# First expert layer of a macaron block as three float32r products, and both high parts by ScalarE

### What does this kernel compute?

```python
def reference_core(x):
    x = x + 0.5 * ffn(layernorm(x))          # top-1 of 8 experts, capacity 1280 rows each
    x = x + attn(layernorm(x))
    x = x + 0.5 * ffn(layernorm(x))

# ffn, after routing: buf is [8 experts, 1280 rows, 128]
hdn  = relu(einsum('ecd,edf->ecf', buf, w1) + b1)     # 128 -> 512: the layer that the change touches
eout = einsum('ecf,efd->ecd', hdn, w2) + b2           # 512 -> 128
out  = gathered(eout) * top_prob * keep

# attn: q, k with rotary positions, 16 heads
scores = einsum('bhqd,bhkd->bhqk', q, k) * scale
attn   = softmax(scores);  out = einsum('bhqk,bhkd->bhqd', attn, v) @ w_out.T + residual
```

### Which lines change?

The first layer becomes three float32r products in one PSUM group: high weights by high rows, low weights by high rows, high weights by low rows. ScalarE's copy out of PSUM now rounds to the high part of the rows (`qh[:, 0]`); VectorE makes the low part as PSUM minus high part (`qh[:, 1]`), and both parts of an expert's `w1` (into `ql`), one expert ahead. These tiles are otherwise idle outside attention. The weights of the first two experts of a stage are loaded ahead of that stage, and the others' `w1` and `w2` between the first and the second chunk of rows. In attention, ScalarE makes the high part of q too, between its copy of tile 1 and its exponentials of tile 2; VectorE no longer does. Two semaphores that only one of the two expert stages uses are made for that one alone.

```diff
...
                 self.out = s("ex_out")
                 self.oid = s("ex_oid")
                 self.kept = s("ex_kept")
-                self.xrow = s("xrow")
+                self.xrow = s("xrow") if r else None
 
         ffn = [Ffn(0, RESID, y_d), Ffn(1, RW, out_d)]
 
...
         a_cos = sem("a_cos")
         a_sin = sem("a_sin")
         a_sum = sem("a_sum")
-        a_high = [sem("a_high0"), sem("a_high1")]
+        a_high = sem("a_high")
         a_low = sem("a_low")
         a_s = sem("a_s")
         a_max = sem("a_max")
...
                 for dst, src in later[n:n + 1]:
                     sp.dma_start(dst, src).then_inc(s_load, 16)
 
+            def weights(f, e):
+                sp.dma_start(w1s[:, e % 2, :], w1_d[:, e * FF:(e + 1) * FF]).then_inc(f.w1[e % 2], 16)
+                sp.dma_start(w2s[:, e % 2, :, :], w2_d[:, e * FF:(e + 1) * FF].rearrange(
+                    "p (c d) -> p c d", d=D)).then_inc(f.w2[e % 2], 16)
+
             def ffn_dma(f, scattered, zeroed=None):
 
+                for e in range(2) if f.width == RESID else ():
+                    weights(f, e)
                 for par, k in scattered:
                     sp.wait_ge(f.scat[par], 16 * GT * k)
                 for i in range(EXP // 2):
...
                                          ).then_inc(f.rows[par][c], 16)
 
                         rows(0)
-                        sp.dma_start(w1s[:, par, :], w1_d[:, bass.ds(e * FF, FF)]).then_inc(f.w1[par], 16)
+                        if e >= 2:
+                            weights(f, e)
                         rows(1)
-                        sp.dma_start(w2s[:, par, :, :], w2_d[:, bass.ds(e * FF, FF)].rearrange(
-                            "p (c d) -> p c d", d=D)).then_inc(f.w2[par], 16)
                         rows(2)
                         if zeroed:
                             zero(zeroed.slots[bass.ds(e * CAP, CAP), :], 2, CAP, s_zeroed[1])
...
                 c, b = n % PAIRS, n // PAIRS
                 if n + 1 < STEPS:
                     swap(n + 1)
+                if n in (2, 3):
+                    weights(ffn[1], n - 2)
                 if c == 0 and b < BATCH - 1:
 
                     load_y(b + 1)
...
 
                 def low(z):
 
-                    pool.wait_ge(a_high[z], n + 1)
+                    pool.wait_ge(a_high, n * 2 + (z + 1))
                     g.tensor_tensor(ql[:, par, z, :], qk[:, z, :], qh[:, par, z, :].bitcast(F32), ALU.subtract
                                     ).then_inc(a_low, 1)
 
...
                             k = (par * len(CHUNKS) + c) % 2
 
                             act.wait_ge(f.tr, q + 1)
-                            act.copy(xT[:, k, 0:w * P], ps[:, k, 0:w * P]).then_inc(f.trc, 1)
+                            act.copy(qh[:, 0, k, 0:w * P], ps[:, k, 0:w * P]).then_inc(f.trc, 1)
                             for h in range(0, FC, 2):
 
                                 act.wait_ge(f.h, q * FC + (h + 1))
...
                 act.wait_ge(a_up, n * 2 + (z + 1))
                 act.copy(rope_t[:, z, :], ps[:, M_BANK, :]).then_inc(a_raw, 1)
 
-            def high(n):
+            def high(n, z):
 
                 if n >= 2:
                     act.wait_ge(a_s, n * 4 - 4)
-                act.wait_ge(a_sum, n * 2 + 2)
-                act.copy(qh[:, n % 2, 1, :], qk[:, 1, :]).then_inc(a_high[1], 1)
+                act.wait_ge(a_sum, n * 2 + (z + 1))
+                act.copy(qh[:, n % 2, z, :], qk[:, z, :]).then_inc(a_high, 1)
 
             def exps(n, par, v):
 
...
                     exps_of_logits(ffn[1], b - 1)
 
                 evac(n, par, 1)
+                if n + 1 < STEPS:
+                    high(n + 1, 0)
                 exps(n, par, 2)
 
                 if n + 1 < STEPS:
-                    high(n + 1)
+                    high(n + 1, 1)
                 exps(n, par, 3)
                 evac(n, par, 2)
                 if c == 2 and route:
...
             l_out_v(0, S_BANK + 3)
             for z in range(2):
                 raw(0, z)
-            high(0)
+            for z in range(2):
+                high(0, z)
             for n in range(STEPS):
                 pair(n)
             evac(STEPS - 1, 1, GT - 1)
...
                     pe.wait_ge(f.hs, q * 2 + 2)
                     pe.wait_ge(f.hv, q * 2 + 2)
 
-                    pe.wait_ge(f.trc, q + 1)
+                    pe.wait_ge(f.trl, q + 1)
                     for h in range(FC):
-                        pe.matmul(ps[:, 2 + h, 0:w * P], w1s[:, par, h * P:(h + 1) * P], xT[:, k, 0:w * P],
-                                  start=True, stop=True).then_inc(f.h, 1)
+                        for t, (part, low) in enumerate(((0, 0), (1, 0), (0, 1))):
+                            last = pe.matmul(ps[:, 2 + h, 0:w * P], ql[:, par, part, h * P:(h + 1) * P],
+                                             qh[:, low, k, 0:w * P], start=(t == 0), stop=(t == 2))
+                        last.then_inc(f.h, 1)
 
                 def rows(q, par, c):
                     t0, w = CHUNKS[c]
...
                             rows(i * n + (c - 2), (c - 2) // len(CHUNKS), (c - 2) % len(CHUNKS))
                         if c < n:
                             if c % len(CHUNKS) == 0:
-                                pe.wait_ge(f.w1[par], i * 16 + 16)
+                                pe.wait_ge(f.w1_split, (i * 2 + par) * 2 + 2)
                             hidden(q, par, c % len(CHUNKS))
 
             def l_turn(n, bank):
...
 
                 dve.sem_inc(f.kept, 2)
                 dve.sem_inc(f.out, 2 * len(CHUNKS))
+
+                def split(e):
+
+                    if e >= 2:
+                        dve.wait_ge(f.h, (e - 1) * len(CHUNKS) * FC)
+                    dve.wait_ge(f.w1[e % 2], e // 2 * 16 + 16)
+                    V.tensor_copy(ql[:, e % 2, 0, :], w1s[:, e % 2, :]).then_inc(f.w1_split, 1)
+                    dve.wait_ge(f.w1_split, e * 2 + 1)
+                    V.tensor_tensor(ql[:, e % 2, 1, :], w1s[:, e % 2, :], ql[:, e % 2, 0, :].bitcast(F32), ALU.subtract
+                                    ).then_inc(f.w1_split, 1)
+
+                def lows(q, w):
+
+                    dve.wait_ge(f.trc, q + 1)
+                    V.tensor_tensor(qh[:, 1, q % 2, 0:w * P], ps[:, q % 2, 0:w * P],
+                                    qh[:, 0, q % 2, 0:w * P].bitcast(F32), ALU.subtract).then_inc(f.trl, 1)
+
+                for e in range(2):
+                    split(e)
                 for i in range(EXP // 2):
                     n = 2 * len(CHUNKS)
 
...
                         last.then_inc(f.out, 1)
 
                     for c in range(n + 2):
+                        if c < n:
+                            lows(i * n + c, CHUNKS[c % len(CHUNKS)][1])
                         if c >= 2:
                             rows(c - 2)
                         if c < n:
...
                                 nc.vector.tensor_scalar(hid[c % 2][:, h, 0:w * P], ps[:, 2 + h, 0:w * P],
                                                         b1[:, bass.ds((i * 2 + par) * FC + h, 1)], 0.0,
                                                         ALU.add, ALU.max).then_inc(f.hv, 1)
+                            if cc == len(CHUNKS) - 1 and 2 <= i * 2 + par + 1 < EXP:
+                                split(i * 2 + par + 1)
 
 
             def l_add(n):
...
                 dve.wait_ge(a_s, n * 4 + (v + 1))
                 nc.vector.tensor_reduce(negmax[:, v % 2, :], ps[:, S_BANK + v % 2 * 2:S_BANK + v % 2 * 2 + 2, :], AX,
                                         ALU.max, negate=True).then_inc(a_max, 1)
-
-            def high(n):
-
-                if n >= 2:
-                    dve.wait_ge(a_s, n * 4 - 4)
-                dve.wait_ge(a_sum, n * 2 + 1)
-                nc.vector.tensor_copy(qh[:, n % 2, 0, :], qk[:, 0, :]).then_inc(a_high[0], 1)
 
             def evac(n, par, v):
 
...
                 evac(n, par, 1)
                 if n >= 1:
                     add_out(n - 1, (n - 1) // PAIRS)
-                if n + 1 < STEPS:
-                    high(n + 1)
 
                 maxima(n, 3)
                 if c == 0 and route:
...
             l_out(0, S_BANK + 2)
             l_plus(0)
             dve.sem_inc(a_add, 2)
-            high(0)
             for n in range(STEPS):
                 pair(n)
             recip(STEPS - 1, 1)
```

More of the change, by code:

```diff
@@ L193, in __init__ @@
                 self.routed = s("routed")
-                self.slot = s("slot")
+                self.slot = s("slot") if r else None
                 self.scat = [s(f"scat{k}") for k in range(RING if r == 0 else RB)]
@@ L201, in __init__ @@
                 self.trc = s("ex_trc")
+                self.trl = s("ex_trl")
+                self.w1_split = s("ex_w1_split")
                 self.h = s("ex_h")
```

### Where does the old version spend its time?

How to read it: one execution, slowest core, us unless ns; L and a number is a source line. 1 busy time by engine, 2 the same in 40 slices (tenths; PEclk the granted TensorE clock), 3 DMA queues, 4 the chain that set the end, 5 groups by cost and what they waited for, 6 DMA issues and landing times.

```text
span 2442.3 us, 45830 instructions
## 1 busy us (share of the span) xinstructions
PE 2218.8 (91%) x16032; PEld 1559.9 (64%) x16032; DVE 1651.6 (68%) x3188; ACT 1502.2 (62%) x3593; POOL 1720.0 (70%) x1702
## 2 busy tenths in 40 slices
PE   4499669999999999999999999999999999996896
PEld 4367446666666666666666666666666666664675
DVE  7434347777777777777777777777777777774343
ACT  4222247777777777776767676767676767674221
POOL 5735457777777878787877787878787878774344
PEclk9999879999999999999999999999999999998898
DMA  8254211111211111212121212121212121210431
GB/s 260 99 186 159 75 57 41 56 52 45 62 44 61 51 59 49 61 44 62 44 62 44 62 49 65 45 66 40 66 40 66 42 66 46 61 44 33 145 124 63
DMA packets 99379, 170.73 MB, mean 70 GB/s; under 512 B 17360, under 2 KB 35152, under 8 KB 98832
## 3 DMA queue, kind: packets, MB, share of 16 engines
q1 hardware_dynamic: 88912, 144.59, 18.5%
q0 software_dynamic: 10240, 23.22, 2.7%
HBM read 36.38 MB, written 47.48 MB: 34 GB/s over the span
## 4 chain that ended last, share of the span: by engine, by line
PE 68%; DVE 11%; POOL 6%; ACT 5%; issue 4%; DMA 1%; DVEq 0%; SPq 0%; ACTq 0%; POOLq 0%
PE ps L930 15%; PE ps L915 15%; PE ps L902 12%; PE ps L890 7%; PE ps L821 6%; PE ps L834 6%; POOL ql L505 4%; DVE arena L1270 3%; PE ps L943 2%; PE ps L951 2%; DVE negmax L1256 2%; DVE oT L1292 2%; DVE x L1296 2%; DVE qh L1264 1%; ACT bcs L676 1%
## 5 line engine op out<-in xcount | busy, mean ns | idle before, releaser
L660 ACT ACTIVATE probs<-ps,negmax 128x512 f32<-128x512 f32 x1024 | 696.2, 687 | 241.8 <-DVE negmax L1256 241.6
L1256 DVE TENSOR_REDUCE negmax<-ps 128x2 f32<-128x1024 f32 x512 | 624.0, 1219 | 49.1 <-PE ps L902 43.5
L1270 DVE COPY arena<-ps 128x512 f32<-128x512 f32 x512 | 352.8, 689 | 370.3 <-PE ps L915 370.2
L491 POOL TENSOR_TENSOR qk<-rope_t,rope 128x512 f32<-128x512 f32 x256 | 326.8, 1279 | 323.1 <-ACT rope_t L646 284.7
L915 PE MATMUL ps<-ident,probs 128*128 128x128 f32 x4096 | 549.3, 277 | 1.7 <-DVE carry L1146 1.1
L915 PEld LDWEIGHTS ps<-ident,probs 128*128 128x128 f32 x4096 | 453.8, 141 | 138.1 <-issue 118.6
L930 PE MATMUL ps<-arena,ckv 128*64 128x256 f32 x4096 | 498.6, 386 | 9.8 <-ACT arena L668 8.7
L930 PEld LDWEIGHTS ps<-arena,ckv 128*64 128x64 f32 x4096 | 271.9, 136 | 214.7 <-issue 88.0
L505 POOL TENSOR_TENSOR ql<-qk,qh 128x512 fp32r<-128x512 f32 x256 | 327.4, 1300 | 46.5 <-DVE qh L1264 46.5
L668 ACT COPY arena<-ps 128x512 f32<-128x512 f32 x512 | 299.5, 585 | 95.7 <-PE ps L915 95.1
L500 POOL TENSOR_TENSOR qk<-qk,rope_t 128x512 f32<-128x512 f32 x256 | 329.1, 1286 | 36.7
(11 more groups left out here) (136 smaller groups left out, 2796.3 us busy)
## 6 DMA issues: line engine op xcount, KB each, us to landing
rope_t<-rope_t SPq DMA_DIRECT2D x512, 128.0 KB, 2.1
stack<-parts SPq DMA_DIRECT2D x64, 256.0 KB, 4.3
slot_rows<-zeros SPq DMA_DIRECT2D x8, 1290.0 KB, 8.4
arena<-slot_rows SPq DMA_DIRECT2D x16, 516.0 KB, 5.5
slot_rows<-zeros SPq DMA_DIRECT2D x1, 5200.0 KB, 22.1
arena<-slot_rows SPq DMA_DIRECT2D x16, 260.0 KB, 3.5
expert_rows<-zeros SPq DMA_DIRECT2D x16, 256.0 KB
w1s<-in_w SPq DMA_DIRECT2D x16, 256.0 KB, 4.3
```

The lines of the kernel that those rows point to most:

```text
L491: g.tensor_tensor(qk[:, z, :], rope_t[:, z, :], rope[:, 2 * z, :], ALU.mult).then_inc(a_cos, 1)
L660: act.activation(probs[:, v % 2 * 2 + h, :], ps[:, S_BANK + v % 2 * 2 + h, :], ACT.Exp, bias=negmax[:, v % 2, h:h + 1], accum_out=den[:, p ...
L1256: nc.vector.tensor_reduce(negmax[:, v % 2, :], ps[:, S_BANK + v % 2 * 2:S_BANK + v % 2 * 2 + 2, :], AX, ALU.max, negate=True).then_inc(a_m ...
L1270: nc.vector.tensor_copy(pT[:, par, 1, :, v * P:(v + 1) * P], ps[:, T_BANK + 1, :].rearrange("p (c q) -> p c q", c=GT)).then_inc(a_pTb, 1)
```

### How fast was the old version?

| what | value |
|---|---|
| time, median of 3 runs | 2444.3 us (2442.73 to 2444.97) |
| the profiled execution: time, span | 2444.12 us, 2442.3 us |
| granted clock of TensorE, mean | 0.98 |
| busy share of the span | PE 91%, DVE 68%, ACT 62%, POOL 70% |
| PE busy from 120 to 290 us (first experts) | 153.43 of 170 us |
| PE busy from 320 to 2235 us (attention) | 1844.45 of 1915 us |
| PE busy from 2235 to 2442 us (last rows, second experts) | 158.94 of 207 us |
| one high part: by VectorE, by ScalarE (median) | 0.549 us, 0.618 us |
| one pass of GpSimd over 512 columns (mean) | 1.28 to 1.30 us |

### Did it help?

Run time went down by 1.6%.

The changed kernel takes 2406.0 us (median of 4 runs, 2404.42 to 2406.89) against 2444.4 us before: 38.4 us less, ratio 0.9843 with a 95% interval from 0.9826 to 0.9860. The forecast was 2412 us, between 2392 and 2434.

The account below looks back on a forecast made before the run. TensorE was taken to bound the expert stages; in attention its scores' matmuls waited nearly always for GpSimd's low part, with TensorE the next limit. 2444 - 16 (experts) - 16 (attention) = 2412 us, between 2392 and 2434.

Parts of the forecast that it names:

- 16 us from the expert stages: Expert stages: float32r products save TensorE 27 us, uncovered VectorE subtractions cost 11 us; net 16 us less.
- 16 us from attention: Attention loop: GpSimd starts 0.3 us earlier, TensorE gives back about 0.13 us in 127 steps, 16 us less.
- The way in which the forecast might have failed: Attention, ScalarE: moved copy waits for GpSimd's sum, delays exponentials over 0.3 us a step, 40 us: 2468 us; slower 0.05.

### Why was the prediction right, and where a term was off?

The forecast was 2412 us as the sum of 16 us from the expert stages and 16 us from attention; the kernel took 2406.0 us, 38.4 us less than before. The main cause is in attention: with the copy of q moved to ScalarE and nothing else changed the kernel took 24.3 us less, as GpSimd no longer stands 0.36 us a step for VectorE's copy and TensorE's wait for GpSimd's low part falls from 32.4 to 15.4 us. With the experts' change alone it took 14.1 us less. The two add up to the whole.

1. *In the expert stages TensorE sets the time, and twelve float32r products are cheaper than eight float32 passes: 27 us less.* Right. A long chunk went from 3.60 to 3.02 us on TensorE and a short one from 1.89 to 1.67. The forecast had 0.7 and 0.3 us, with twelve products at 2.9 us. Its own figures, 0.50 us for the first product and 0.23 for each of eleven more, make 3.03 us, and so a saving of 0.57; that the whole came to 27 us all the same is partly luck. In the first two chunks of a pair the float32 series was longer, 3.67 us, and in the other four the new series starts 0.08 us earlier after the second layer. All 48 chunks took 126.4 us where they took 151.3, and with the earlier starts the saving is 27.5 us. With the products put back to float32 and the splits and waits left in, the kernel was 27.6 us slower than the changed one. The Trainium skill, page "FP8 and Floating Point Precision", section "TensorE Precision Notes", counts four passes of the array for a true float32 product. The traces fit that: a float32 matmul of 512 columns adds 0.86 us to a series, as two records of 0.43 us each, and a float32r product adds about 0.23 us, so the float32 one is worth 3.7 of them. The forecast calls the two records passes; each lasts nearly as long as two float32r products. Three float32r products take 0.69 us where the float32 one takes 0.86.

2. *VectorE's subtraction delays the first two chunks of each pair by 0.7 us, 11 us in all, and is hidden in the others.* Right. These chunks wait 1.49 us where they waited 0.77, in all 16 places, 11.5 us; in the later chunks it starts 0.2 to 2.4 us after the low part has landed and never waits. Splits, waits and early loads together cost 13.5 us: so much slower than the kernel with attention's change alone was the one that kept them without the float32r products. The 2 us beyond the waits weren't traced.

3. *VectorE's splits of the weights fit into its idle time.* Right: they take 0.41 and 0.69 us an expert, 1.1 us where the forecast had 1.3, and no wait of TensorE ends on them inside a stage.

4. *In attention the moved copy fits into ScalarE's idle 0.53 us, GpSimd starts its low part 0.3 us earlier, and TensorE gives back its wait.* Right as a mechanism, with a part of it that the forecast didn't name. The copy starts at once and takes 0.62 us, GpSimd's gap of 0.36 us is gone in seven of the eight places of a sequence (in the fourth 0.39 us stay), and TensorE's wait for the low part fell by 17 us, from 32.4 to 15.4. Three runs part the start of the low part from VectorE's relief. With both copies put behind ScalarE's exponentials of tile 2, so that VectorE stayed relieved but GpSimd stood 0.76 us in a step for the copy, the kernel took 2451.3 us, 45 us more than the changed one and more than the kernel before: without the early start there is no gain. With VectorE held for 0.56 us a step by a copy from PSUM that nobody waits for, it took 2404.3 us: nothing lost in sum, though some steps lost 4.5 us together and others won 5.7. But with VectorE held by a copy from SBUF to SBUF, the start of the low part left early, it took 2422.3 us, and 16 of the 24 us were gone: the low part of q then took 1.46 us instead of 1.28. So the early start is needed and doesn't suffice; a VectorE copy from SBUF to SBUF at that place takes most of the gain back, as it and GpSimd hold each other up. The gap of 0.36 us was in part of the same kind. In the kernel before, VectorE's copy ended 0.28 to 0.29 us after the end of GpSimd's sum of k in 125 of 127 steps, whether it had begun 0.25 or 1.16 us before that end. How the 24.3 us divide between VectorE's place in the order and this contention, no run shows.

5. *This is worth 0.13 us in 127 steps, 16 us.* This term was mis-sized: it measured 24.3 us, 0.19 us a step. The forecast took TensorE's wait for the low part as the only one that would go. It fell by the 17 us above, but another wait went with it: TensorE's 4.2 us for `xT`, ScalarE's normalised rows of the next sequence, in the fifth step of each sequence. It hung on VectorE's maxima of the last tile and so on the moved copy; with an idle copy from PSUM ahead of those maxima 4.0 us of this wait came back. There VectorE's copy had taken 0.97 us beside GpSimd's sum, against 0.55 in the median of all steps. The rest is not idle time. Over the 127 steps from the first to the last, 23.4 us shorter in the trace, TensorE's idle time fell by 18.7 us (60.4 to 41.7), and the time covered by its matmuls by 4.7 us (1823.7 to 1819.0), though they are the same matmuls. Matmuls that follow each other closely overlap in the records, and one that had to wait doesn't; that this makes the 4.7 us is likely and not shown. The mean also hides that three of the eight steps of a sequence, the first, second and fifth, gain 0.35 to 0.55 us each, the third 0.08 us and the others nearly nothing. In the fourth and the sixth TensorE waits for other things, 8.7 us for ScalarE's copy of the transposed probabilities and 19 us for the next sequence's split latents; in the seventh and eighth it had hardly a wait to give back.

The way in which the forecast might have failed, ScalarE held up by waiting for GpSimd's sum, did not come: the sum of q was ready 0.74 us before the copy started in most steps, and 0.3 us before in the fifth step of a sequence, where it was tightest. A bad place of the copy fails by another way. Moved behind one more pair of exponentials, it made GpSimd wait and not ScalarE, and attention took 23.6 us more than before instead of 23.0 us less.

### What carries over to other kernels?

Three float32r products in place of one float32 product pay on TensorE by about a sixth of a long chunk's time; the low part of the moving operand has to be made under cover of other matmuls, since an uncovered one takes back 0.7 us each time. Where one small operation is moved between engines, look for the idle gap in the receiving engine's order and at who starts after it: the place of a 0.6 us copy in ScalarE's order decided between 23 us gained and 24 us lost in attention. An idle time of VectorE is no free room for work on SBUF while GpSimd works on its critical part: charge it by what it does to the other engine.

### What did the runs show of the hardware?

VectorE and GpSimd hold each other up when both want SBUF, and the one that starts later pays most. The kernel before shows it in the copy of q itself:

```profile
1216.63 1.27 POOL L500 TENSOR_TENSOR qk<-qk,rope_t 128x512 f32<-128x512 f32 x1
1216.74 1.44 DVE L1264 CAST qh<-qk 128x512 fp32r<-128x512 f32 x1
1218.26 2.51 POOL L505 TENSOR_TENSOR ql<-qk,qh 128x512 fp32r<-128x512 f32 x2 [0.36 <-DVE qh L1264]
```

VectorE's copy, begun 0.11 us behind GpSimd's sum of k, took 1.44 us and ended 0.28 us after it. In 125 of 127 steps it ended 0.28 to 0.29 us after that sum, with a length of 0.55 us when it began late and up to 1.44 us when it began early. A cast of the same form on VectorE in the expert stage, with no such work of GpSimd beside it, took 0.41 us, and ScalarE's copies of the same tiles took 0.61 to 0.63 us in every step.

An idle VectorE copy from SBUF to SBUF, begun 0.22 us ahead of GpSimd's low part, took 0.55 us and made this low part 1.46 us instead of 1.28; begun 0.14 us behind it, once, it took 1.41 us. The low parts' mean rose from 1.30 to 1.38 us and the kernel lost 16 us. A copy of the same length out of PSUM left the low part at 1.28 us, was never longer than 0.56 us, and cost nothing in sum. An addition of two SBUF tiles on VectorE took 0.87 us and stretched the low part of k from 1.28 to 1.73 us when it began 0.27 us ahead of it; begun 0.19 us behind its start, it took 1.63 us and left the low part as it was. The Trainium skill, page "SBUF — State Buffer", section "Who interferes with whom", has a pair of SBUF ports that VectorE and GpSimd share, held for a whole instruction by the one that issues first. By it a VectorE instruction with at most one SBUF input does not contend outside the fast two-port modes, which copies and casts can enter, one with two SBUF inputs contends with a GpSimd instruction that reads SBUF, and a reduction never contends. VectorE's copies that ended 0.28 us after GpSimd's sum, however early they had begun, fit the first of this. The runs agree on which operations disturb and which don't: the reductions out of PSUM, 1.22 us in the median, never took more than 1.23 us.
